# Local attention's values copied out of PSUM by VectorE, first transposes ahead of the fills, steps in another order

### What is the reference?

```python
xn = _layernorm(x, axis=-1)
s = _L0_attn_ref(xn, ...)        # q: 8 heads, k and v shared, softmax over 1024 rows, Wout, layer norm
g = _silu(_L0_ffn_ref(xn, ...))  # two layers of:
    h = shift_token(x)
    q, k, v = jnp.split(h @ wqkv, 3, axis=-1)
    q, k = rotary_xpos(l2norm(q) * qs, l2norm(k) * ksc)
    x = x + local_attention(q, k, v) @ wo
    h = layer_norm(shift_token(x))
    a, g = jnp.split(h @ w1 + b1, 2, axis=-1)
    x = x + (a * gelu(g)) @ w2 + b2
x = x + s * g
```

### What does the change do?

The list is put in another order throughout; the number of fill matmuls, 19, stays. At the start `scale.0`, `turnx.0` and `project.0` stand ahead of all fills, and 8 fills in place of 5 stand ahead of `T.0`. The `keep` step is VectorE's, with the same copies. One load, `rope0`, is issued two places later, behind `x_others` and `vec`. Of the list's diff the head and the end are shown.

```diff
-    fill.2 fill.2 fill.1 scale.0 xstats.0 xroot.0 xnorm.0 turnx.0 lanes.0 early.0 project.0 project.1
-    scalecopy.0 table.0 xstats.1 xroot.1 raw.0 projectv.0 sine.0 square.0 raw.1 square.1 cosine.0 lengths.0
-    rotate.0 xnorm.1 root.0 turnx.1 scale.1 lengths.1 cosine.1 norm.0 lanes.1 sine.1 root.1 rotate.1 xstats.2
-    norm.1 early.1 acopy.0 acopy.1 project.2 T.0 scalecopy.1 keep.0 q.0 fill.1 T.1 square.2 raw.2 copyqk.0
-    copyqk.1 project.3 qsq.0 square.3 lengths.2 table.1 xroot.2 root.2 bound.0 raw.3 cosine.2 xnorm.2
-    lengths.3 scores.0 aturn.2 fill.2 projectv.1 acopy.2 kv.0 maximum.0 maximum.1 qlen.0 sine.2 sine.3
-    rotate.2 norm.2 exp.0 keep.1 exp.1 weights.0 weights.1 fill.2 project.4 probs.0 fill.1 probs.1 qroot.0
-    root.3 cosine.3 qunit.0 rotate.3 norm.3 ksq.0 square.4 fill.3 copyprobs.0 vcopy.0 copyprobs.1 klen.0
...
-    gelu.7 gate.6 gate.7 up.8 gelu.8 gate.8 values.8 values.9 take.8 take.9 down.2 output.5 avalues.30 store.2
-    ogain.0 residual.5 shift.3 mstats.3 mroot.3 mnorm.3 aexp.31 avalues.31 sums.3 divide.3 turnh.3 otanh.0
-    geluready.1 geluready.2 geluready.3 copyh.3 up.9 up.10 up.11 gelu.9 gelu.10 gelu.11 gate.9 gate.10 gate.11
-    alinear.1 ystats.1 down.3 oput.0 yroot.1 ynorm.1 store.3 otanh.1 ogain.1 oput.1
+    xstats.0 xroot.0 xnorm.0 scale.0 scalecopy.0 turnx.0 lanes.0 early.0 project.0 raw.0 table.0 sine.0
+    xstats.1 xroot.1 fill.2 fill.2 project.1 projectv.0 square.0 square.1 raw.1 cosine.0 lengths.0 rotate.0
+    lengths.1 root.0 xnorm.1 keep.0 norm.0 cosine.1 sine.1 scale.1 fill.1 fill.1 turnx.1 fill.2 T.0 lanes.1
+    early.1 acopy.0 scalecopy.1 acopy.1 copyqk.0 project.2 square.2 projectv.1 q.0 root.1 rotate.1 xstats.2
+    norm.1 table.1 xroot.2 lengths.2 root.2 bound.0 T.1 keep.1 xnorm.2 project.3 copyqk.1 raw.2 cosine.2
+    square.3 qsq.0 raw.3 lengths.3 scores.0 maximum.0 qlen.0 maximum.1 aturn.2 fill.2 fill.1 acopy.2 fill.3
+    kv.0 fill.4 sine.2 sine.3 rotate.2 cosine.3 norm.2 exp.0 exp.1 weights.0 weights.1 project.4 ksq.0 vcopy.0
+    raw.4 qroot.0 root.3 rotate.3 qunit.0 klen.0 norm.3 probs.0 probs.1 copyprobs.0 copyprobs.1 values.0
+    values.1 take.0 qhigh.0 take.1 square.4 T.2 T.3 copyqk.2 copyqk.3 project.5 square.5 table.2 qlow.0
...
+    mstats.2 maximum.9 mroot.2 mnorm.2 exp.8 exp.9 weights.8 weights.9 turnh.2 ascores.30 ascores.31 copyh.2
+    up.6 up.7 gelu.6 gelu.7 probs.8 probs.9 copyprobs.8 copyprobs.9 gate.6 up.8 gelu.8 gate.7 gate.8 values.8
+    values.9 down.2 take.8 take.9 output.5 avalues.29 store.2 ogain.0 residual.5 shift.3 mstats.3 mroot.3
+    mnorm.3 aexp.30 aexp.31 geluready.0 avalues.30 avalues.31 sums.3 divide.3 turnh.3 copyh.3 up.9 up.10 up.11
+    otanh.0 gelu.9 gelu.10 gelu.11 alinear.1 oput.0 gate.9 gate.10 ystats.1 gate.11 down.3 yroot.1 ynorm.1
+    store.3 ogain.1 geluready.1 geluready.2 geluready.3 otanh.1 oput.1
@@ -444,9 +444,9 @@
                 (rope[:, 0], rope_in[:, 0], "rope00"),
                 (wqkv_sb[:, 0, INNER:2 * INNER], wqkv[:, 0, INNER:2 * INNER], "wqk0_second"),
                 (wqkv_sb[:, 0, 2 * INNER:QKV], wqkv[:, 0, 2 * INNER:QKV], "wv0"),
-                (rope[:, 1:TILES], rope_in[:, 1:TILES], "rope0"),
                 (x_in[:, WINDOW_TILES:SLOTS, :], x[xw:, :].rearrange("(t p) d -> p t d", p=P), "x_others"),
                 (vec[:, :], vec_in, "vec"),
+                (rope[:, 1:TILES], rope_in[:, 1:TILES], "rope0"),
                 (wkv_sb[:, :], wkv, "wkv"),
                 (masks[:, :, :], masks_in, "masks"),
                 (identh[:, :], identh_in, "identh"),
@@ -633,13 +633,6 @@
                     if u >= 2:
                         act.wait_ge(roots_asked, asked_number[("lengths", u - 2)])
                     act.activation(sq[:, u % 2, :], psX[:, u % 2, :], ACT.Square).then_inc(f_squared, 1)
-                elif kind == "keep":
-                    act.wait_ge(f_values, u + 1)
-                    if u == 0:
-
-                        act.activation(v_mix[EXTRA:HALF, 0, :, :], heads(psV[EXTRA:HALF, :]),
-                                       ACT.Copy).then_inc(f_extra_kept, 1)
-                    act.activation(v_own[:, u, :, :], heads(psZ[:, :]), ACT.Copy).then_inc(f_kept, 1)
                 elif kind == "copyqk":
                     act.wait_ge(f_qkT_psum, u + 1)
                     n, s = tile_of(u), UNITS[u][2]
@@ -876,6 +869,12 @@
                     t = heads(pr[:, u % 2, :], LATER)
                     DVE.tensor_tensor(t, t, weight_sum[:, u % 2, :].unsqueeze(2).to_broadcast([P, LATER, P]),
                                       ALU.mult).then_inc(f_weights, 1)
+                elif kind == "keep":
+                    dve.wait_ge(f_values, u + 1)
+                    if u == 0:
+
+                        DVE.tensor_copy(v_mix[EXTRA:HALF, 0, :, :], heads(psV[EXTRA:HALF, :])).then_inc(f_extra_kept, 1)
+                    DVE.tensor_copy(v_own[:, u, :, :], heads(psZ[:, :])).then_inc(f_kept, 1)
                 elif kind == "residual":
                     l, f = u // TILES, u % TILES
                     dve.wait_ge(f_linear, output_of(u) + 1)
```

More of the change, by code:

```diff
@@ L18 @@
-    copyqk.1 project.3 qsq.0 square.3 lengths.2 table.1 xroot.2 root.2 bound.0 raw.3 cosine.2 xnorm.2
-    lengths.3 scores.0 aturn.2 fill.2 projectv.1 acopy.2 kv.0 maximum.0 maximum.1 qlen.0 sine.2 sine.3
-    rotate.2 norm.2 exp.0 keep.1 exp.1 weights.0 weights.1 fill.2 project.4 probs.0 fill.1 probs.1 qroot.0
-    root.3 cosine.3 qunit.0 rotate.3 norm.3 ksq.0 square.4 fill.3 copyprobs.0 vcopy.0 copyprobs.1 klen.0
-    values.0 values.1 raw.4 take.0 take.1 qhigh.0 T.2 T.3 copyqk.2 copyqk.3 project.5 qlow.0 qT.0 square.5
@@ L23 @@
[L23 to L52, removed]
@@ new lines @@
+    kv.0 fill.4 sine.2 sine.3 rotate.2 cosine.3 norm.2 exp.0 exp.1 weights.0 weights.1 project.4 ksq.0 vcopy.0
+    raw.4 qroot.0 root.3 rotate.3 qunit.0 klen.0 norm.3 probs.0 probs.1 copyprobs.0 copyprobs.1 values.0
+    values.1 take.0 qhigh.0 take.1 square.4 T.2 T.3 copyqk.2 copyqk.3 project.5 square.5 table.2 qlow.0
+    lengths.4 cosine.4 qT.0 qTcopy.0 kroot.0 scores.1 kunit.0 khigh.0 lengths.5 output.0 table.3 sine.4 root.4
+    root.5 maximum.2 klow.0 maximum.3 exp.2 exp.3 residual.0 rotate.4 weights.2 weights.3 raw.5 sine.5 table.4
@@ new lines @@
+    table.5 q.1 kT.0 projectv.2 kTcopy.0 probs.2 probs.3 copyprobs.2 copyprobs.3 qsq.1 ascores.0 values.2
+    values.3 take.2 take.3 kTcopy.1 cosine.5 keep.2 norm.4 rotate.5 qlen.1 norm.5 fill.1 T.4 output.1
+    ascores.1 qroot.1 residual.1 shift.0 mstats.0 mroot.0 qunit.1 mnorm.0 aexp.0 ascores.2 T.5 aexp.1 copyqk.4
+    aexp.2 ascores.3 ascores.4 aexp.3 aexp.4 ascores.5 ascores.6 expready.0 copyqk.5 aexp.5 turnh.0 scores.2
+    copyh.0 qhigh.1 up.0 up.1 gelu.0 gelu.1 qlow.1 qT.1 qTcopy.1 gate.0 maximum.4 gate.1 up.2 gelu.2 maximum.5
@@ new lines @@
+    gate.2 nroot.0 kvals.0 add.1 add.2 add.3 add.4 add.5 ascores.7 avalues.0 avalues.1 down.0 avalues.2
+    avalues.3 store.0 turnx.2 lanes.2 aexp.6 aexp.7 exp.4 early.2 exp.5 ascores.8 ascores.9 project.6 raw.6
+    square.6 avalues.4 avalues.5 add.7 weights.4 join.0 lengths.6 project.7 aexp.8 aexp.9 probs.4 ascores.10
+    sine.6 root.6 ascores.11 copyprobs.4 avalues.6 avalues.7 sums.0 values.4 cosine.6 weights.5 square.7
+    lengths.7 rotate.6 norm.6 aexp.10 aexp.11 raw.7 take.4 ascores.12 ascores.13 aexp.12 aexp.13 T.6 copyqk.6
@@ new lines @@
+    probs.5 project.8 raw.8 ascores.14 ascores.15 rowscores.0 add.9 add.10 cosine.7 divide.0 expready.1
+    copyprobs.5 square.8 expready.2 aexp.14 aexp.15 avalues.8 values.5 avalues.9 avalues.10 avalues.11
+    avalues.12 avalues.13 sine.7 add.11 sine.8 cosine.8 lengths.8 ascores.16 ascores.17 root.7 root.8 add.12
+    add.13 rowmax.0 rotate.7 rotate.8 take.5 aexp.16 output.2 rowexp.0 rowweights.0 ascores.18 aexp.17
+    ascores.19 aexp.18 aexp.19 residual.2 norm.7 norm.8 projectv.3 ascores.20 ascores.21 shift.1 keep.3
@@ new lines @@
+    mstats.1 mroot.1 mnorm.1 add.15 join.1 rowturn.0 avalues.14 avalues.15 aexp.20 rowcopy.0 rowvalues.0
+    rowtake.0 aexp.21 projectv.4 turnh.1 T.7 rowoutput.0 copyh.1 up.3 gelu.3 sums.1 rowresidual.0 keep.4
+    gate.3 divide.1 T.8 up.4 up.5 ascores.22 copyqk.7 copyqk.8 gelu.4 gelu.5 scores.3 gate.4 gate.5 down.1
+    store.1 maximum.6 ascores.23 aexp.22 aexp.23 ascores.24 turnx.3 alinear.0 add.17 add.18 add.19 add.20
+    add.21 lanes.3 maximum.7 ystats.0 early.3 exp.6 weights.6 yroot.0 project.9 project.10 raw.9 sine.9
@@ new lines @@
+    square.9 exp.7 projectv.5 probs.6 raw.10 square.10 lengths.9 root.9 sine.10 cosine.9 ynorm.0 weights.7
+    cosine.10 lengths.10 rotate.9 root.10 add.23 join.2 rotate.10 norm.9 norm.10 avalues.16 aexp.24 avalues.17
+    avalues.18 avalues.19 avalues.20 avalues.21 ascores.25 probs.7 ascores.26 copyprobs.6 values.6 avalues.22
+    avalues.23 keep.5 aexp.25 copyprobs.7 values.7 aexp.26 sums.2 ascores.27 take.6 take.7 T.9 ascores.28
```

(6 more changed lines are left out.)

### What does the profiler show before the change?

One profiled execution on the slowest core, in us unless ns is written; L12 is line 12 of the kernel. 1 busy time (PEld: TensorE's weight loads), 2 busy tenths in 40 slices (PEclk: granted clock), 3 DMA queues, 4 the chain that ended last, 5 costly groups with the idle time before them and its releaser, 6 DMA issues.

```text
span 122.6 us, 2937 instructions; the slowest of 8 cores (121.9 to 122.6 us)
## 1 busy us (share of the span) xinstructions
PE 113.7 (93%) x986; PEld 72.4 (59%) x990; DVE 89.0 (73%) x206; ACT 93.5 (76%) x245; POOL 79.7 (65%) x89
## 2 busy tenths in 40 slices
PE   6998988999999999999999999999999999999740
PEld 2333243767675876764576756667456786785630
DVE  1404999899988979155999875469999958445982
ACT  4005379899999999989988985898996659988500
POOL 5206898897687949992599598759999885001010
PEclk9997799999999999999999999999999999999995
DMA  2899999512000030000000003003001000000000
GB/s 68 183 218 267 290 331 339 150 39 49 0 5 3 17 69 5 0 0 0 0 5 0 3 0 84 7 17 76 0 0 43 0 5 0 0 8 0 0 21 21
DMA packets 4994, 7.12 MB, mean 58 GB/s; under 512 B 690, under 2 KB 2866, under 8 KB 4980
## 3 DMA queue, kind: packets, MB, share of 16 engines
q1 hardware_dynamic: 4980, 6.94, 20.5%
HBM read 5.37 MB, written 0.13 MB: 45 GB/s over the span
## 4 chain that ended last, share of the span: by engine, by line
PE 73%; ACT 10%; issue 8%; DVE 6%; POOLq 0%; POOL 0%; DVEq 0%
PE psV L1034 12%; PE psS L1018 12%; PE psX L1240 5%; PE psX L1094 5%; PE psS L956 4%; PE psY L1121 4%; PE psY L1161 3%; PE psZ L1172 3%; PE psZ L1110 3%; PE psY L1141 3%; PE psY L1147 3%; PE psX L1250 3%; ACT pr L671 2%; PE psZ L1010 2%; ACT raw L630 2%
## 5 line engine op out<-in xcount | busy, mean ns | idle before, releaser
L549 POOL TENSOR_TENSOR pool_sum<-pool_sum,p 128x512 f32<-128x512 f32 x16 | 20.6, 1285 | 1.9
L621 ACT ACTIVATE p<-psS 128x512 f32<-128x512 f32 x32 | 18.3, 607 | 2.9 <-PE psS L1018 2.7
L514 POOL TENSOR_TENSOR rn<-ss,neg_half 128x8 f32<-128x8 f32 x11 | 18.4, 1677 | 3.1 <-DVE ss L849 3.1
L557 POOL TENSOR_TENSOR rot<-raw,table 128x256 f32<-128x256 f32 x22 | 15.9, 747 | 3.9 <-ACT raw L630 3.7
L1018 PE MATMUL psS<-qT,kT 128*128 128x512 f16 x64 | 18.1, 380 | 0.0
L1034 PE MATMUL psV<-p,a_values 128*64 128x256 f32 x128 | 16.6, 389 | 0.0
L671 ACT ACTIVATE pr<-psY,less 128x128 f32<-128x128 f32 x40 | 14.1, 385 | 0.0
L1034 PEld LDWEIGHTS psV<-p,a_values 128*64 128x64 f32 x128 | 8.0, 136 | 4.9 <-issue 1.5
L514 POOL TENSOR_TENSOR frs<-f_var,neg_half 128x1 f32<-128x1 f32 (+1 forms) x4 | 2.4, 591 | 11.8 <-DVE f_var L910 11.8
L927 DVE SCALAR_TENSOR_TENSOR gT<-psX,vec,gT 128x128 f32<-128x128 f32 (+3 forms) x11 | 4.1, 384 | 6.9 <-ACT gT L711 6.9
L854 DVE TENSOR_TENSOR psX<-psX,table 128x512 f32<-128x512 f32 x11 | 7.6, 693 | 2.0 <-ACT sq L635 1.4
(11 more groups left out here) (189 smaller groups left out, 296.7 us busy)
## 6 DMA issues: line engine op xcount, KB each, us to landing
v_mix<-v_own SPq DMA_DIRECT2D x11, 128.0 KB, 2.3
wqkv_sb<-in_wqkv SPq DMA_DIRECT2D x3, 256.0 KB, 4.6
wqkv_sb<-in_wqkv SPq DMA_DIRECT2D x1, 768.0 KB, 10.1
w_sb<-in_w SPq DMA_DIRECT2D x1, 682.0 KB, 7.9
wo_sb<-in_wo SPq DMA_DIRECT2D x2, 256.0 KB, 8.7
w_sb<-in_w SPq DMA_DIRECT2D x1, 384.0 KB, 8.6
x_in<-in_x SPq DMA_DIRECT2D x2, 128.0 KB, 3.4
rope<-in_rope SPq DMA_DIRECT2D x2, 128.0 KB, 5.6
```

What stands on the lines that cost most here:

```text
L514: pool.tensor_tensor(dst, src, neg_half[:, 0:src.shape[1]], ALU.pow).then_inc(roots_done, 1)
L549: pool.tensor_tensor(pool_sum[:, :], before_it, p32[:, u % RING, :], ALU.add).then_inc(a_pool_added, 1)
L557: final = pool.tensor_tensor(dst[:, :, :, a:a + hd], src[:, :, :, c:c + hd], sines[:, :, :, a:a + hd], ALU.mult)
L621: act.activation(p32[:, u % RING, :], psS[:, u % 2, :], ACT.Exp, scale=ATT_SCALE).then_inc(a_exps, 1)
```

### How fast was the old version?

| what | value |
|---|---|
| median of 3 runs | 124.4 us (124.38 to 125.01) |
| profiled execution, its own time | 124.39 us |
| its span, slowest core | 122.6 us |
| spans of the 8 cores | 121.9 to 122.6 us |
| TensorE busy | 113.7 us (93%) |
| ScalarE busy | 93.5 us (76%) |
| VectorE busy | 89.0 us (73%) |
| GpSimd busy | 79.7 us (65%) |

### What was expected?

TensorE was taken as the limit from about 22 to 112 us, a chain of small steps ahead of it; 0.3 to 0.5 us (start) and 0.65 us (fills), overlapping, summed to 0.9: 124.4 - 0.9 = 123.5 us, range 122.2 to 125.2.

### What happened to the run time?

Run time went up by 3.2%.

The changed kernel takes 128.91 us (median of 4 runs, 128.69 to 129.02) where the kernel before takes 124.58 us beside it; the ratio on record is 1.0324 with a 95% interval of 1.0292 to 1.0356 (the two medians alone give 1.035). The profiled execution took 128.94 us at a span of 127.1 us.

A forecast was written before the change was run, and what follows sets the result against it.

The forecast's parts named there:

- the earlier transposes: At the start: first transposes, no longer behind five fills, some 2.0 us sooner, with 0.3 to 0.5 us left at first scores.
- three fewer fills behind the start: In the part TensorE limits: 8 instead of 5 fills stand ahead of the first rotated transposes, saving 3 x 0.215 = 0.65 us.
- the other reordering and the tail: Rest of the list and the kernel's end, a chain of small steps with the same lengths: counted as zero.
- Moving the six copies: Middle of the kernel: 3.6 us of copies from ScalarE to VectorE give nothing by itself, as both wait for TensorE.
- The strongest way to a slower time: VectorE limits from 12 to 35 us: copies add 2.4 us, earlier start returns about 1.0, giving 125.8 us; slower had chance 0.18.

### Why was the prediction wrong?

The prediction gave 123.5 us, faster by the earlier transposes and three fewer fills behind the start. The kernel took 128.91 us. The main cause is the start: with the changed start alone (all steps up to the first scores) and everything behind it as in the kernel before, the kernel took 127.53 us, 3.2 us of the 4.3 lost. What makes the start this late is TensorE's clock. In one execution of the changed kernel the four cores that were still at 1.2 GHz at the first transposes (0.69 us) start the first scores at 24.42 to 24.66 us and end at 126.9 to 127.1 us; the four that were at 2.4 GHz by then (0.44 us) start them at 21.41 to 22.54 us and end at 123.9 to 125.0 us. Against the 21.42 us of the kernel before's slowest core that is a loss of 3.0 to 3.2 us with the late clock, and of 0 to 1.1 us without.

On the slowest core the first scores start at 24.66 us instead of 21.42, and this 3.24 us splits into three terms. All three lie on VectorE: in the kernel before it works without a gap from 12.1 us to the first scores, and in the changed kernel its one gap from 12.2 us to the first scores is 1.01 us.

- **1.06 us, the first value projection starts later** (15.18 us for 14.12). VectorE sees it as the gap, which ends at 15.12 us with a square taken from the projection behind the fills. The prediction took the five fills ahead of the transposes for a delay of 2.0 us. In the kernel before TensorE works from 1.18 us on and is at 2.4 GHz when the transposes come (0.44 us). In the changed kernel it goes from the warm-up matmuls to two spreading steps on 2 rows, the transposes, and a gap of 0.78 us; on four of eight cores it is still at 1.2 GHz at 12.7 us. Those cores spread the scales in 2.0 us instead of 1.05, transpose in 0.69 instead of 0.44, and run the four fills between the first projections in 1.89 us. The kernel before meets the lower level too, but later: on its slowest core the granted clock is 0.50 from 11 to 13 us, so the 1.06 us are what is left of a difference. On which cores the clock rises late differs from execution to execution: in four of the changed kernel 9 of 32 core spans were 126.8 to 127.1 us, at least one in each, and the others 123.4 to 125.5. The Trainium skill's "TensorE: Matmul & The Clock Gate" (What's actually happening) says that the lower level is the default and that activity releases it; the trace agrees as to the start, where ten warm-up matmuls took 4.45 us, and the levels, 0.47 us for a fill there and 0.215 us later. With five fills put back ahead of the transposes all cores transposed in 0.44 us and the changed kernel took 127.14 us, 1.8 us less, of which this term is about 1.0 and the third about 0.8 on the core read; with this one move made in the kernel before it took 125.62 us, 0.6% more, though over all executions the median core's span fell from 122.5 to 121.9 us: the slowest core sets the time.
- **1.37 us, the two copies on VectorE** (0.68 + 0.69), between the value projection and the first scores. VectorE has no gap there from 15.7 us on. The prediction saw these copies, and expected the earlier start to pay for them. With the fills in front, the value projection as early as before and the copies on VectorE, the first scores came 1.39 us later than before. The change moves seven copies, two for the first tile, and not the six of the prediction, at 0.68 to 0.69 us each for 0.60.
- **0.81 us, the scaling of the second pair of rows**, 1.41 us for two instructions that took 0.60 us in the kernel before. It starts behind GpSimd's rotation (15.65 to 17.05) and ends just after it. In the traces of all eight kernels together, on eight cores each, it took 1.01 to 1.54 us on the 15 cores where the rotation began between 0.07 us ahead of it and 0.30 us behind, and 0.59 to 0.60 us on the 49 others. It isn't the clock's: three of the four cores with the early clock have it too. The prediction had no such term. The Trainium skill's "SBUF — State Buffer" (SBUF: two separate sides) says that VectorE and GpSimd share a port pair under an exclusive lock, held for a whole instruction. These rows agree for the rotation; beside GpSimd's root step (13.50 to 15.14 us in the kernel before) the same scaling took 0.60 us. No run moved the rotation alone, so the lock as the cause isn't shown.

The step that failed first is that the transposes, moved ahead of five fills, start 2.0 us sooner and that 0.3 to 0.5 us of it is left at the first scores: on the slowest core it was 0.93 us sooner, at half the clock, and -3.24 us at the first scores. On the core where the clock rose earliest, the transposes started 2.71 us sooner than on the slowest core of the kernel before, the value projection 1.37 us and the first scores 0.01 us: there the two copies took what was left. The load issued two places later was not tried by itself; the step that reads it, GpSimd's second table, starts at 18.62 us right behind its root step, so nothing on this core waits for the load.

The step on the fills, 0.65 us for three fewer behind the start (two fewer behind the first scores, 11 for 13), didn't show: the way from the first scores to the end took 102.4 us instead of 101.2. Nor did it with the changed start and the old rest, where two fills and a value projection fewer lie on that way and it again took 101.2 us; a busy TensorE, read as the limit from 22 us on, had room for them. That the other reordering and the tail count as zero was wrong by this 1.2 us. With the old start and the changed rest the stretch behind the shared keys' projection again took 1.3 us more than before. The marks of the trace put 0.2 us of it ahead of the first softmax sums (66 us), 0.6 us between there and 100 us, and 0.5 us behind. In the last part the two last exponentials stand behind the last feed-forward norm, where one did, so from that norm's shift to the last sums it takes 1.51 us instead of 1.07. None of these parts was tried by itself; why 66 to 100 us costs 0.6 us stays open.

"Moving the six copies (3.6 us) from ScalarE to VectorE gives nothing by itself in the middle" held only where the list is fitted to it. On the old list it cost 8.5%: on the slowest core the first scores came 3.2 us later, and the third tile's copy came 4.6 us after its data on VectorE. In the changed list it made no clear difference: on ScalarE the way from the value projection to the first scores was 1.3 us shorter, but the rest 2 us longer, and the time was 129.30 us (ratio 1.0303 to 1.0361, for 1.0292 to 1.0356).

The strongest way to a slower time was named rightly in part, as VectorE's load at the start; its time, 125.8 us, counted on about 1.0 us of an earlier start, where the slowest core's value projection came 1.06 us later, and had nothing for the rest of the list.

### What carries over to other kernels?

Work whose result nobody reads can still be what makes the next work fast: before moving it back, read from the matmul durations at which clock level the steps behind it will run, on every core, since the slowest core sets the time. When an instruction moves to another engine, look at what stands ahead of it in that engine's own order and at when its data is ready; its duration alone says little. A change that reorders the whole program has a term for the reordering even where the work is the same, and zero is a guess.

### What did the runs show of the hardware?

The granted clock of the records did not show the level of the start: on core 1 of the changed kernel every stretch of 1 us from 9 to 14 us reads 1.00, while the fills in it take 0.47 us each, over twice the 0.215 us of a fill later on. One of these stretches (bounds, length, busy us of TensorE, its weight loads, VectorE, ScalarE and GpSimd, granted clock, DMA share, GB/s):

```profile
11.00:12.00 1.00, 1.00 (x3) 0.32 (x3) 0.00 (x0) 0.96 (x2) 0.28 (x1) 1.00 0.85 276
```

So in the profiled execution of the changed kernel the cores with the highest mean clock, 0.997 to 0.998, are the slowest, and those with 0.984 to 0.985 are 2 to 3 us faster, while in the kernel before the core with 0.998 is the fastest (121.9 us): the mean alone doesn't say at which level the start ran. The moment of the rise differs between cores of one execution of one program: the transposes at 1.2 GHz on four cores and at 2.4 GHz on the other four.
